# A decoder layer on one core: local queries and keys projected first, their products a turn ahead, three product tiles, the loop written out

### Which function is being tuned?

```python
x = x + _L0_attn_ref(_layernorm(x), w_qkv, b_qkv, w_proj, b_proj, bias_table)
#   windows of 8 tokens (shifted by 4), 16 heads of 16: softmax(q k' / 4 + bias) v, projection
x = x + _L0_xattn_ref(_layernorm(x), ctx_768, Wq, Wk, Wv, Wo, bo)
#   16 heads of 64, 77 keys: softmax(q k' / 8) v, projection
x = x + _L0_ffn_ref(_layernorm(x), router_w, router_b, w1, b1, w2, b2)
#   top1 = argmax(x router_w + router_b); (a * sigmoid(g)) w2[top1] + b2[top1]
```

### What does the change do?

- The 12 pieces of the qkv projection are taken in a new order: queries and keys of all four pairs first (8 pieces), then the values. They begin one head earlier.
- GpSimd starts on the score products as soon as the 8 pieces are done, six of them in b = 0 and two in b = 1; softmax moves to the end of b = 1 and the start of b = 2, the value products to b = 2 and the start of b = 3.
- Products go into three tiles in turn: `tmp1` and the room of `wk` and `wv`, which only the prologue uses. `xw` holds only rows after the first group; it is loaded for the group after next in b = 1, and its statistics are taken in b = 3.
- Most sums on VectorE move from between the head outputs to places around the start of the next sequence, the residuals and the maxima.
- On GpSimd, `bias_x1` and `add_projection_bias` are done later, and the normalisation scale `norm2(j + 1)` of b = 0 comes after three score products.
- On TensorE, the turn of the normalised rows `XN2'` comes after the logits, and in b = 3 the last output turn before the projection.
- The loops over the middle turns are written out in Python instead of run by the engines.

```diff
+QKV_ORDER = [(pair, part) for pair in range(WS // 2) for part in range(2)] + [(pair, 2) for pair in range(WS // 2)]
+QKV_SCORES = 8
+        products = [tmp1[:], wk[:].rearrange("p k n -> p (k n)").rearrange("p (i c) -> p i c", i=WS),
+                    wv[:].rearrange("p k n -> p (k n)").rearrange("p (i c) -> p i c", i=WS)]
...
-            eng.wait_ge(consumed, item + 1)
+            eng.wait_ge(consumed, item + 1 if n == 0 else item)
...
 # SyncE
-                    sp.wait_ge(consumed, 2 + TMP_ITEMS * (g + 1))
-                    load_windows(g + 1)
+                    if b == 1 and g + 2 < NG:
+                        sp.wait_ge(wa_full, (g + 1) * WA_ITEMS + 4)
+                        load_windows(g + 2)
...
 # GpSimd
+                    bias_x1(j, b)
+                    if not last:
+                        add_projection_bias(j + 1, b + 1, (g * 2 + (b + 1) // 2 + 1) * 32)
+                    if more and b == 0:
+                        settle(g, b)
+                        pool.wait_ge(wd_done, 1 + WD_ITEMS * n + QKV_SCORES)
+                        scores_of(0, 1, 2)
...
                     if not last:
                         norm2(j + 1)
                     if more and b == 0:
-                        pool.wait_ge(wd_done, 1 + WD_ITEMS * (n + 1))
-                        scores_of(0, 1)
+                        scores_of(3, 4, 5)
...
 # VectorE
                     for u in range(CH):
                         head_outputs(u, j, b, last)
-                        if more and b == 1 and u in (1, 4, 6):
-                            sum_scores(n, {1: 2, 4: 3, 6: 4}[u])
-                        if more and b == 3 and u % 2:
-                            sum_values(n, 4 + u // 2)
+                        if more and b == 1 and u == 3:
+                            sum_scores(n, 6)
+                        if more and b == 2 and u in (3, 6):
+                            sum_values(n, u // 3 - 1)
+                        if more and b == 3 and u in (3, 5):
+                            sum_values(n, 6 + u // 5)
+                    if more and b == 0:
+                        sum_scores(n, 0)
                     if not last:
                         start_sequence(j, b)
+                    if more and b == 0:
+                        sum_scores(n, 1)
                     residual2(0, g, j, b, last)
                     logits("LOG", j, b, last)
+                    if more and b == 0:
+                        sum_scores(n, 2)
                     if not last:
                         maxima(0, j, b)
+                        if more and b == 0:
+                            sum_scores(n, 3)
+                        if more and b == 2:
+                            sum_values(n, 3)
                         maxima(1, j, b)
+                        maxima(2, j, b)
+                        maxima(3, j, b)
                     if not first:
                         choose(j - 1)
-                        maxima(2, j, b)
-                        maxima(3, j, b)
...
 # every engine
-            with pe.Fori(1, NG - 1) as g:
+            for g in range(1, NG - 1):
                 turn(g, True)
```

More of the change, by code:

```diff
@@ L82, in __init__ @@
     def __init__(self, eng, sem):
[L83 to L93, removed]
+        self.eng, self.sem, self.n = eng, sem, 0
     def done(self, ins):
@@ L98, in done @@
         self.n += 1
-        self.eng.wait_ge(self.sem, self.turn * self.per_turn + (self.before + self.n))
+        self.eng.wait_ge(self.sem, self.n)
 def then(eng, ins, sem, value):
@@ L175, in trunk @@
         tmp1 = sb("tmp1", [P, WS, C])
-        products = [xw, tmp1]
+        first_products = [xw[:], tmp1[:]]
+        products = [tmp1[:], wk[:].rearrange("p k n -> p (k n)").rearrange("p (i c) -> p i c", i=WS),
+                    wv[:].rearrange("p k n -> p (k n)").rearrange("p (i c) -> p i c", i=WS)]
         idle = sb("idle", [P, 1])
@@ L270, in Dd, with product_of_item @@
             return at(D_ORDER, D_FIRST, D_END, D_BANKS, name, j, b, last)
+        def product_of_item(n, i):
+            return first_products[i % 2] if n == 0 else products[(n * TMP_ITEMS + i) % 3]
         def product_count(n, i):
-            if isinstance(n, int) and n == 0:
+            if n == 0:
                 return (i // WS) * len(POOL_FIRST) + POOL_FIRST.index(i % WS) + 1
@@ L284, in make_product @@
                 w = probs[:, :, query * H:(query + 1) * H].unsqueeze(3).to_broadcast([P, WS, H, D1])
-                o = products[i % 2][:].rearrange("p k c -> p (k c)").rearrange("p (h d k) -> p k h d", h=H, d=D1)
+                o = product_tile.rearrange("p k c -> p (k c)").rearrange("p (h d k) -> p k h d", h=H, d=D1)
             else:
@@ L288, in make_product @@
                 w = qkv[:, query:query + 1, 0:C].to_broadcast([P, WS, C])
-                o = products[i % 2][:]
+                o = product_tile
             done(tensor_tensor(o, a, w, ALU.mult))
@@ L357, in turn @@
             def turn(g, more):
-                if more:
-                    sp.wait_ge(consumed, 2 + TMP_ITEMS * (g + 1))
-                    load_windows(g + 1)
+                if g == 0:
+                    sp.wait_ge(consumed, 2 + TMP_ITEMS)
+                    load_windows(1)
                 for b in range(GB):
                     j = g * GB + b
+                    if b == 1 and g + 2 < NG:
+                        sp.wait_ge(wa_full, (g + 1) * WA_ITEMS + 4)
+                        load_windows(g + 2)
                     if more or b < GB - 2:
@@ L500, in store_tokens, with settle @@
                         .then_inc(tokens_stored[b % 2], 16)
+            def settle(g, b):
+                j = g * GB + b
+                if j > 0:
+                    store_tokens(j - 1, b - 1)
+                if j > 1:
+                    scatter_ids(j - 2, (b - 2) % GB)
             def turn(g, more):
@@ L505, in turn @@
                     j = g * GB + b
-                    first = isinstance(g, int) and g == 0 and b == 0
+                    first = g == 0 and b == 0
                     last = not more and b == GB - 1
@@ L518, in turn @@
                         norm3(j - 1)
-                    if more and b == 0:
[L520 to L530, removed]
+                    if more and b == 1:
+                        scores_of(6, 7)
+                    if more and b == 3:
+                        values_of(6, 7)
+                    bias_x1(j, b)
+                    if not last:
+                        add_projection_bias(j + 1, b + 1, (g * 2 + (b + 1) // 2 + 1) * 32)
+                    if more and b == 0:
+                        if g == 0:
+                            rstd1_of(n)
+                        settle(g, b)
+                        pool.wait_ge(wd_done, 1 + WD_ITEMS * n + QKV_SCORES)
+                        scores_of(0, 1, 2)
+                    if not more:
+                        settle(g, b)
                     if more and b == 2:
@@ L538, in turn @@
                     if more and b == 0:
-                        pool.wait_ge(wd_done, 1 + WD_ITEMS * (n + 1))
-                        scores_of(0, 1)
+                        scores_of(3, 4, 5)
                     if more and b == 1:
-                        scores_of(6, 7)
+                        settle(g, b)
                     if more and b == 2:
[L544 to L548, removed]
+                        values_of(2, 3, 4, 5)
+                        store_tokens(j - 1, b - 1)
+                    if more and b == 3:
+                        if g + 2 < NG:
+                            rstd1_of(n + 1)
+                        scatter_ids(j - 3, (b - 3) % GB)
+                        settle(g, b)
                     if last:
@@ L555, in _ @@
             turn(0, True)
-            with pool.Fori(1, NG - 1) as g:
-                s.loop(g, POOL_STEPS)
+            for g in range(1, NG - 1):
                 turn(g, True)
-                s.turned()
-            s.after_loop(NG - 1)
             turn(NG - 1, False)
@@ L708, in turn @@
                             window_turned(n, 1)
+                        if more and b == 0 and u == 5:
+                            window_turned(n, 2)
+                            window_turned(n, 3)
                         if u == 5 and first:
@@ L740, in turn @@
                             queries_kept(q, j, b)
+                            if more and b == 1 and q == 2:
+                                act.wait_ge(shifted, n + 1)
+                                then(act, nc.scalar.activation(probs[:], probs[:], ACT.Exp), exped, n + 1)
                         maxima_turned(j, b)
@@ L746, in _ @@
             turn(0, True)
-            with act.Fori(1, NG - 1) as g:
+            for g in range(1, NG - 1):
                 turn(g, True)
@@ L797, in sum_scores @@
                 item = n * TMP_ITEMS + i
-                if not (isinstance(n, int) and n == 0) or i in POOL_FIRST:
+                if n > 0 or i in POOL_FIRST:
```

(91 more changed lines are left out.)

34 lines of the change are left out of this document (10 added, 24 removed).

### Where does the old version spend its time?

One profiled execution on the slowest core, in us unless ns is written; L12 is line 12 of the kernel. 1 busy time (PEld: TensorE's weight loads), 2 busy tenths in 40 slices (PEclk: granted clock), 3 DMA queues, 4 the chain that ended last, 5 costly groups with the idle time before them and its releaser, 6 DMA issues. The chain is left out here.

```text
span 1413.5 us, 23308 instructions
## 1 busy us (share of the span) xinstructions
PE 1223.1 (87%) x8032; PEld 1003.3 (71%) x8032; DVE 854.1 (60%) x1501; ACT 597.0 (42%) x987; POOL 652.9 (46%) x541
## 2 busy tenths in 40 slices
PE   5999798877897887888788699993699999999996
PEld 3655566666665665656656577772699999999996
DVE  3777336665435576344576334333788888888883
ACT  1343423433413343322334244441466666666662
POOL 5446127556216666114846422222345555555552
PEclk9999899998999899899899899996799999999998
DMA  7433201112011021110120321101656766666660
GB/s 183 126 117 108 56 19 41 24 19 70 16 26 31 13 39 33 42 31 11 39 33 19 121 41 41 32 19 22 213 188 232 238 231 233 225 219 221 206 199 5
DMA packets 95395, 133.59 MB, mean 95 GB/s; under 512 B 42394, under 2 KB 76908, under 8 KB 89411
## 3 DMA queue, kind: packets, MB, share of 16 engines
q1 hardware_dynamic: 79299, 111.30, 26.1%
q0 software_dynamic: 16000, 21.07, 5.5%
HBM read 113.04 MB, written 24.73 MB: 97 GB/s over the span
## 5 line engine op out<-in xcount | busy, mean ns | idle before, releaser
L1736 PE MATMUL psH<-xhigh,whigh 128*128 128x256 f32 x736 | 209.3, 284 | 7.9 <-DVE wlow L1584 6.5
L1736 PE MATMUL psH<-xlow,whigh 128*128 128x256 f32 x736 | 206.9, 281 | 0.0
L1736 PE MATMUL psH<-xhigh,wlow 128*128 128x256 f32 x736 | 206.9, 281 | 0.0
L450 POOL TENSOR_TENSOR ve<-mv,eps 128x2 f32<-128x2 f32 x32 | 6.2, 193 | 348.8 <-DVE mv L908 175.0
L1258 PE MATMUL psD<-vo,pT 128*128 128x128 f32 x1024 | 139.7, 285 | 31.2 <-DVE o L892 31.0
L1584 DVE TENSOR_TENSOR wlow<-staged,whigh 128x2048 fp32r<-128x2048 f32 x69 | 158.5, 2298 | 0.0
L1258 PEld LDWEIGHTS psD<-vo,pT 128*128 128x128 f32 x1024 | 130.2, 200 | 39.5 <-DVE o L892 24.6
L1736 PEld LDWEIGHTS psH<-xhigh,whigh 128*128 128x128 f32 x736 | 141.2, 192 | 8.6 <-issue 6.8
L1653 ACT ACTIVATE whigh<-staged 128x2048 fp32r<-128x2048 f32 x69 | 132.3, 1919 | 28.1 <-PEq L147 16.3
L1736 PEld LDWEIGHTS psH<-xlow,whigh 128*128 128x128 f32 x736 | 140.2, 190 | 0.0
L1736 PEld LDWEIGHTS psH<-xhigh,wlow 128*128 128x128 f32 x736 | 140.0, 190 | 0.0
(11 more groups left out here) (208 smaller groups left out, 2723.2 us busy)
## 6 DMA issues: line engine op xcount, KB each, us to landing
staged<-in_L_ffn_w SPq DMA_DIRECT2D x69, 1024.0 KB, 5.1
tokens<-out_rows POOLq DMA_DIRECT2D x32, 256.0 KB, 7.8
kT<-k_cols SPq DMA_DIRECT2D x16, 308.0 KB, 8.0
vo<-v_rows SPq DMA_DIRECT2D x16, 308.0 KB
xb<-in_x SPq DMA_DIRECT2D x32, 128.0 KB
b2s<-in_L_ffn_b SPq DMA_DIRECT2D x23, 128.0 KB
k_cols<-qT SPq DMA_DIRECT2D x4, 616.0 KB
v_rows<-pT SPq DMA_DIRECT2D x4, 616.0 KB
```

What stands on the lines that cost most here:

```text
L1736: ins = mm(psH[:, q % 2 * PAIR + c, part, :], lhs, rhs, start=i == 0, stop=i == len(passes) - 1)
```

### How fast was the old version?

| | us |
|---|---|
| median of 3 runs | 1413.79 (1408.73 to 1415.9) |
| the profiled execution | 1415.32 |
| its span | 1413.5 |
| TensorE matmul busy | 1223.1 (87%) |
| VectorE busy | 854.1 (60%) |
| GpSimd busy | 652.9 (46%) |
| ScalarE busy | 597.0 (42%) |

### What happened to the run time?

The edit saved 6.6% of the run time.

| | before, us | after, us |
|---|---|---|
| median | 1413.53 (4 runs) | 1320.28 (1317.3 to 1323.1, 4 runs) |
| ratio, 95% interval | | 0.934 (0.931 to 0.938) |
| span of the profiled execution | 1413.5 | 1315.2 |
| first matmul of the experts' hidden layer | 994.9 | 896.0 |

The kernel is 93 us faster by the medians; the spans of the two profiled executions, from which all that follows is read, differ by 98.3 us. All of it lies in the trunk: from the experts' first hidden matmul to the end of the span it is 418.6 us before and 419.2 after.

A forecast was written before the change was run, and what follows sets the result against it. The prediction took an often interrupted TensorE as the pacer, idle 108 us in the three turns with local attention. It summed 35 + 7 - 12 + 8 = 38 us saved, giving 1376 us, between 1345 and 1408.

The forecast's parts named there:

- The loss at the divisions: Turns with local attention: TensorE's waits for psD (31.0 us) and o2 turns (23.0 us); about 35 us taken away.
- The additions: Sums between the maxima and, on GpSimd once a turn, a second normalisation behind three products: together perhaps 12 us more.
- The clock: On TensorE, less idling should give back clock, about 8 us.
- The loop: Written out, it gives a few us more at the turns' ends; its extra instructions cost some of that.
- The rows loaded ahead: Separate tiles let the next rows be loaded and their statistics taken a turn earlier: about 7 us for three turns.
- The slower way: Products ahead of normalisation, sums ahead of residuals and maxima stop TensorE about 25 us a turn: about 1445 us; slower 0.13.

### Why was the prediction wrong?

The forecast was faster, 1376 us between 1345 and 1408. The direction and the place were right: TensorE's pauses in the three turns with local attention, beside VectorE's divisions of the head outputs. The size was not: 93 us were gained where 38 were forecast.

Three terms of the sum were mis-sized. It took 12 us off for new waits between the maxima and at a normalisation, and the waits there fell by 15.5 us (7.6 us of new waits arose elsewhere). It gave 8 us to the clock, and it was 28.5. It gave 35 us to the divisions, and it was 50. Three things stood in the sum at nothing: the stores on GpSimd between the products, the loop, and TensorE's wait for the last sum of values, which fell from 9.7 to 1.0 us.

**The main cause.** Each engine takes its instructions in order, and before the change long work stood ahead of short work that TensorE waited for. GpSimd issued token stores and scatters between products, VectorE stood up to 5.6 us in the sum of a product that was not there, the divisions behind that sum came late, and TensorE stood for a free bank. With only these stores and scatters moved behind the products, in the old kernel, the time fell from 1414 to 1380 us and VectorE's waits for products from 37.1 to 11.4 us. That is the larger of the two parts of the change that were run alone; the other is the loop. The whole change cut VectorE's waits for products from 37.1 to 7.9 us and TensorE's idle time in the three turns from 112.7 to 44.3 us.

**The loss at the divisions.** TensorE waited 54 us for divisions, 31.0 for a free bank (`psD`) and 23.0 to turn the head outputs. The prediction took 35 of them away. They fell by 50, to 4. Its reason was half wrong: it laid the waits to the sums standing ahead of the divisions, each waiting for a product, and to the two tiles. It did not see the stores between the products, and six waits, of 5.6 us at most, made 26.9 of the 37.1 us that VectorE waited for products. Three further sums of 2.29 us among the head outputs of a sequence without local attention, with data that was ready, cost it 1.8 us together. So what hurt there was less a sum's work than a sum that stood waiting. Not all is lateness: with the local softmax alone put back among the head outputs, the new kernel took 1332.8 us, 12 us more.

**The additions.** The prediction took 12 us off the gain, for sums between the maxima and a normalisation scale behind three products. The wait behind the maxima fell instead, from 19.2 to 6.1 us. The diff holds a likely reason that was overlooked: the routing choice stood between the second and third pair of maxima (2.9 us from 656.6 us on in the trace before) and now comes after the fourth; that was not run by itself. The normalisation behind three products cost nothing: the wait for its rows is 13.0 us in the three turns, 15.4 before. That needs the third tile: with two tiles in the new kernel a product waited 2.39 us for a sum, TensorE 4.25 us for the rows of the normalisation behind it (1.95 with three tiles), and the kernel took 1333.7 us. What did come in addition is 7.6 us ahead of the queries, which the forecast had not named.

**The clock.** The prediction gave 8 us to it; it was 28.5 in the two profiles, and 21.1 where the busy time after is taken from another execution with the same instructions in these three turns (its only edit was six added sums in the last turn). Before, the clock fell after the pauses. Busy time by stretch at the end of the first turn before (the clock is the third number from the end):

```profile
299.69:325.00 25.31, 23.40 (x152) 17.45 (x151) 15.23 (x34) 12.36 (x23) 14.70 (x12) 1.00 0.04 12
325.00:335.00 10.00, 4.78 (x39) 3.52 (x37) 4.71 (x8) 2.75 (x7) 9.32 (x7) 0.93 0.36 83
335.00:345.00 10.00, 6.47 (x28) 5.86 (x28) 6.49 (x9) 1.45 (x6) 5.05 (x2) 0.67 0.15 35
345.00:355.00 10.00, 8.94 (x35) 7.25 (x35) 2.48 (x9) 2.42 (x7) 1.87 (x5) 0.71 0.35 102
355.00:365.00 10.00, 9.13 (x55) 7.62 (x53) 4.12 (x14) 6.38 (x11) 1.98 (x2) 1.00 0.01 2
```

After a wait of 5.5 us for `psD` the mean clock is 0.67 and then 0.71, which means part of each stretch at 1.2 GHz and part at 2.4. The eight matmuls of the projection take 3.78 us there (the first line below); in the fourth sequence of the second turn after, at a clock of 1.00, they take 1.89 us (the second line):

```profile
345.78 3.78 PE L1086 MATMUL psD<-wproj,oT 128*128 128x256 f32 x8 [0.94 <-ACT oT L594]
...
513.42 1.89 PE L1097 MATMUL psD<-wproj,oT 128*128 128x256 f32 x8
```

So this pause is paid a second time in the work behind it. The Trainium skill, page "TensorE: Matmul & The Clock Gate", section "HAM oscillation — how this bites in real kernels", tells the same of a kernel whose bursts of matmuls are parted by waits for data: each burst begins at the low rate. This trace agrees: the projection behind the pause took twice its time. An estimate of a change that removes pauses should therefore count the busy time at a low clock beside the idle time; here it was 29% of the gain in the three turns.

**The loop.** The prediction expected a few microseconds of the written-out loop, less some for more instructions, and put none into its sum. Alone, in the old kernel, writing it out gave 11 us (ratio 0.9915, 0.9888 to 0.9942).

**The rows loaded ahead.** This was forecast at 7 us. The wait for the normalised window rows fell from 8.6 to 3.1 us; it was not run alone.

**The slower way.** The forecast's strongest way to a slower kernel, new stops of about 25 us a turn behind products, sums and maxima, did not come with this order and three tiles. Half of such a stop is close by: with only the sums of values put back to their old places, the new kernel took 1359 us, about 12 us a turn more, since a late sum held a product for 9.47 us, the product a normalisation, and that ScalarE for 7.58 and TensorE for 6.28 us.

The parts do not add up: 11 us for the loop alone and 34 for the stores alone in the old kernel; 13 for the third tile, 12 for the softmax's place and 39 for the sums' places when each is undone in the new one. They were taken from two different kernels and share pauses, so the gain cannot be divided among them exactly, and what the new place of the routing choice and the rows loaded ahead are worth stays open.

### What carries over to other kernels?

When an engine that paces the work waits for a short instruction, look in that instruction's stream for what stands ahead of it, and then in the stream of whoever that waits for; here the cause was two engines away. Put stores and other work that nobody waits for behind work that somebody does, and give a sum its data before its turn comes: here three sums of 2.29 us with ready data cost 1.8 us together, and one sum that stood 5.56 us for its product cost TensorE 5.69. Price a pause of TensorE with the busy time behind it at the lower clock.

### What did the runs show of the hardware that was not expected?

Written out, the kernel loads no more code than with its loop: with the loop alone written out, the two instruction queues moved 0.84 and 0.26 MB, against 0.88 and 0.34 MB before. The Trainium skill, page "Runtime: NRT & Kernel Launch", section "Instruction fetch mechanics", says that a taken branch out of what has been fetched forces a fetch of its target. The lesser traffic and the 11 us agree with that; no run shows which wait of the loop was such a fetch.

A VectorE instruction on 16 elements a partition, with two inputs from SBUF, can stand until a GpSimd product that runs beside it ends. In the routing choice of the kernel after (timeline, the second turn):

```profile
487.98 3.90 POOL L287 TENSOR_TENSOR tmp<-staged,probs 128x2048 f32<-128x2048 f32 x1
...
489.62 2.16 DVE L927 TENSOR_TENSOR cand<-lg,best 128x16 f32<-128x16 f32 x1
491.82 0.17 DVE L928 TENSOR_TENSOR cand<-cand,e_less 128x16 f32<-128x16 f32 x1
```

It ended 0.1 us before the product, and its like right behind took 0.17 us. The same instruction in the first and the third turn took 2.17 and 2.16 us and ended 0.1 us before a product too; its median over the 16 sequences is 0.17 us. The sums, with one input, take 2.29 us whether or not a product runs beside them.
